# Composing two dense weight matrices into one product, and adding the dense input on VectorE, in a four-layer graph network

## The edit

In the dense stream, wd1 and wd2 are composed once, in the preparation, into w12; the second layer multiplies y1t by w12, so that t2d, its transposes and its copies t2t go away. The variance of the first product is taken by ScalarE straight from PSUM, with the mean's column put into wd1. The product with the identity that added xt in "w2" becomes a VectorE addition ("ux"), after which ScalarE and VectorE do the PReLU from SBUF. In the link stream, "spr" loses its one-column matmuls (8 per tile in pass 4, 4 in passes 5 and 6) and reads a selector copy made by ScalarE ("selm"), now in all of passes 4 to 6. The layer norms of passes 3 and 4 take their sums from the residual addition and from ScalarE squares ("sqv") instead of bn_stats. The link rings own, sf and z get one slot more, and many durations in the planner are changed.

```diff
...
-            add(("T", "w2", d), 2.75, [("V", "h0", d), ("V", "h1", d)], h=c, bank="ring", emptied=[("S", f"nr{c}", d), ("V", f"yb{c}", d)])
-            add(("S", "nr", d), 0.68, [("T", f"w2{c}", d), ("T", "l11", d - 2), ("T", "y1r1", d - 2)], h=c)
-            add(("V", "yb", d), 0.75, [("S", f"nr{c}", d)], h=c)
+            add(("T", "w2", d), 1.85, [("V", "h0", d), ("V", "h1", d)], h=c, bank="ring", emptied=[("V", f"ux{c}", d)])
+            add(("V", "ux", d), 0.75, [("T", f"w2{c}", d), ("T", "l11", d - 2), ("T", "l21", d - 2), ("T", "y1r1", d - 2)], h=c)
+            add(("S", "nr", d), 0.75, [("V", f"ux{c}", d), ("T", "w21", d)], h=c)
             add(("T", "y1r", d), 0.6, [("V", "yb", d)], h=c, bank="ring", emptied=[("V", f"bny{c}", d)])
             add(("V", "bny", d), 0.8, [("T", f"y1r{c}", d), ("V", "mo", d - 1)], h=c)
...
-    both = {"got": Ring(4, 0, stop), "own": Ring(2, 0, stop), "s8": Ring(2, 0, stop), "sf": Ring(3, 0, stop), "res": Ring(3, 0, stop)}
+    both = {"got": Ring(4, 0, stop), "own": Ring(3, 0, stop), "s8": Ring(2, 0, stop), "sf": Ring(4, 0, stop), "res": Ring(3, 0, stop)}
     small = both | {"tab": Ring(2, ng, 2 * ng), "rec": Ring(2, 0, ng)}
-    large = both | {"tab": Ring(2, b, stop), "rec": Ring(2, b, stop), "xo": Ring(2, b, stop), "xl": Ring(1, b, stop), "z": Ring(2, b, stop)}
+    large = both | {"tab": Ring(2, b, stop), "rec": Ring(2, b, stop), "xo": Ring(2, b, stop), "xl": Ring(1, b, stop), "z": Ring(3, b, b + ng)}
     return small, large
...
-                put(("G", "rs", q), 1.05, here("Vst") + [("S", "norm", q - 2)] * (i >= 2))
+                put(("S", "sqv", q), 2.1, total + [("V", "sv", q - 2)] * (i >= 2))
+                put(("V", "sv", q), 0.2, here("Ssqv") + [("V", "sh", q - 2)] * (i >= 2))
+                put(("G", "rs", q), 1.05, here("Vsv") + [("S", "norm", q - 2)] * (i >= 2))
                 put(("V", "sh", q), 0.2, here("Grs"))
-                put(("S", "norm", q), 2.36, here("Vsh"))
+                put(("S", "norm", q), 2.1, here("Vsh"))
...
-                put(("T", "spr", q), 1.2 if p == HOPS else 0.6, here("Vmax", "Ssel"), bank="ring", emptied=here("Vspr"))
+                put(("T", "spr", q), 1.8 if p == HOPS else 1.0, here("Vmax", "Sselm"), bank="ring", emptied=here("Vspr"))
...
                     eng.wait_ge(at("v_out"), ev_no[f"h{f}", d])
                 o = free_bank(eng, name, d)
                 for f in range(2):
-                    T.matmul(o, w2[:, f, h * P:(h + 1) * P], h_t[:, d % 2, f, :], start=(f == 0), stop=False)
-                T.matmul(o, ident[:], xt[:, d % 2, h, :], start=False, stop=True).then_inc(at("t_fill"), 1)
+                    i = T.matmul(o, w2[:, f, h * P:(h + 1) * P], h_t[:, d % 2, f, :], start=(f == 0), stop=(f == 1))
+                i.then_inc(at("t_fill"), 1)
...
-            elif kind == "t2t":
-                for c in range(2):
-                    eng.wait_ge(at("v_out"), ev_no[f"t2{c}", d])
-                turn_rows(eng, name, d, h, t2d)
             elif kind == "l2":
-                for c in range(2):
-                    eng.wait_ge(at("s_out"), ev_no[f"t2t{c}", d])
-                half_product(eng, name, d, h, t2t, wd2)
+                eng.wait_ge(at("d_yb"), 2 * d + 2)
+                half_product(eng, name, d, h, y1t[:, d % 2], w12)
             elif kind == "t3t":
-                for c in range(2):
-                    eng.wait_ge(at("v_out"), ev_no[f"t3{c}", d])
+                eng.wait_ge(at("d_t3"), 2 * d + 2)
                 turn_rows(eng, name, d, h, t3d[:, d % 3])
...
             elif name == "spr":
+
                 eng.wait_ge(at("v_out"), ev_no["max", q])
+                eng.wait_ge(at("l_sm"), j + 1)
                 o = free_bank(eng, name, q)
+                w = 2 * g.heads if p == HOPS else g.heads
                 for k in range(K):
-                    c = slice(k * g.heads, (k + 1) * g.heads)
-                    T.matmul(o[:, c], sf_[:, k * P:(k + 1) * P], fm[:, par, c], start=True, stop=(p != HOPS))
                     if p == HOPS:
 
-                        T.matmul(o[:, c], lgt[0:g.heads, par, k * P:(k + 1) * P], ident[0:g.heads, 0:g.heads], start=False, stop=True)
-                        T.matmul(o[0:1, 2 * hk + k * g.heads:2 * hk + (k + 1) * g.heads], col0[:, k, i:i + 1],
-                                 by_chunk(rec_of(q), recv_w)[:, k, FEAT:recv_w], start=True, stop=True)
-                    m = T.matmul(o[0:1, hk + k * g.heads:hk + (k + 1) * g.heads], col0[:, k, i:i + 1], fm[:, par, c], start=True, stop=True)
+                        T.matmul(o[:, k * w:(k + 1) * w], sm[:, par, k * P:(k + 1) * P], by_chunk(rec_of(q), recv_w)[:, k, recv_w - w:recv_w], start=True, stop=False)
+                        m = T.matmul(o[:, k * w:(k + 1) * w], lgt[0:g.heads, par, k * P:(k + 1) * P], ident[0:g.heads, 0:w], start=False, stop=True)
+                    else:
+                        m = T.matmul(o[:, k * w:(k + 1) * w], sm[:, par, k * P:(k + 1) * P], fm[:, par, k * w:(k + 1) * w], start=True, stop=True)
                 m.then_inc(at("t_fill"), 1)
...
             elif name[:2] == "nr":
-                o = filled_bank(eng, f"w2{h}", d)
-                if d >= 2:
-                    eng.wait_ge(at("t_fill"), max(fill_no["l11", d - 2], fill_no["y1r1", d - 2]) + 1)
-                S.activation(y1t[:, d % 2, h, :], o, ACT.Relu, bias=nb2[:, h:h + 1], scale=-1.0).then_inc(at("d_nr"), 1)
-            elif name[:3] == "t2t":
-                if d >= 1:
-                    eng.wait_ge(at("t_fill"), fill_no["l21", d - 1] + 1)
-                turned(eng, name, d, t2t[:, h, :])
+
+                eng.wait_ge(at("v_out"), ev_no[f"ux{h}", d])
+                eng.wait_ge(at("t_fill"), max(fill_no["w20", d], fill_no["w21", d]) + 1)
+                S.activation(h_t[:, d % 2, h, :], y1t[:, d % 2, h, :], ACT.Relu, bias=nb2[:, h:h + 1], scale=-1.0).then_inc(at("d_nr"), 1)
...
+            elif name in ("sq20", "sq21"):
+                eng.wait_ge(at("d_bq"), 2 * d + h + 1)
                 eng.wait_ge(at("d_sums"), d + 3)
-                square_sums(eng, name, d, t2d, 0, 1.0 / 16)
+                o = filled_bank(eng, f"l1{h}", d)
+                squares_free(eng, name, d)
+                for k in (2 * h, 2 * h + 1):
+                    i = S.activation(squares[:, k, 0:FEAT - 1], o[:, (k % 2) * FEAT:(k % 2 + 1) * FEAT - 1], ACT.Square, scale=1.0 / 16, accum_out=d_acc[:, 0, k:k + 1])
...
             elif name == "selm":
+
                 eng.wait_ge(at("l_sf"), q + 1)
-                if i >= 2:
-                    eng.wait_ge(at("t_fill"), max(fill_no[n, q - 2] for n in ("zq0", "zq1")) + 1)
-                for k in range(K):
-                    m = S.mul(sm[:, par, k * P:(k + 1) * P], sf_of(q)[:, k * P:(k + 1) * P], lastc[:, k, i:i + 1])
-                m.then_inc(at("l_sm"), 1)
+                if q - HOPS * ng >= 2:
+                    eng.wait_ge(at("t_fill"), fill_no["spr", q - 2] + 1)
+                else:
+                    eng.wait_ge(at("l_es"), ng)
+                to_sm, sel = (v.rearrange("p (k m) -> p k m", k=K) for v in (sm[:, par, :], sf_of(q)))
+                if p == HOPS:
+                    for k in range(K):
+                        S.mul(to_sm[:, k, 1:P], sel[:, k, 1:P], lastc[:, k, i:i + 1])
...
+            for c in range(2):
+                V.tensor_scalar(wd1[:, c, 0:FEAT - 1], wd1[:, c, 0:FEAT - 1], last_w[:, c:c + 1], None, ALU.add)
+            V.tensor_copy(wd1[:, :, FEAT - 1], bias_w[:])
+            eng.wait_ge(at("w_pe"), 7)
+            V.tensor_copy(w12[:], bank(2).rearrange("p (c f) -> p c f", c=2))
+            V.tensor_copy(c2[:], bank(3)[:, 0:FEAT])
...
-            elif name in ("yb0", "yb1"):
-                eng.wait_ge(at("d_nr"), 2 * d + h + 1)
-                here = y1t[:, d % 2, h, :]
-                V.scalar_tensor_tensor(here, here, oma[:, 0:1], filled_bank(eng, f"w2{h}", d), ALU.mult, ALU.add).then_inc(at("v_out"), 1)
+            elif kind == "ux":
+                eng.wait_ge(at("s_out"), ev_no[f"xt{h}", d])
+                o = filled_bank(eng, f"w2{h}", d)
+                if d >= 2:
+                    eng.wait_ge(at("t_fill"), max(fill_no[n, d - 2] for n in ("l10", "l11", "l20", "l21", "y1r0", "y1r1")) + 1)
+                V.tensor_tensor(y1t[:, d % 2, h, :], o, xt[:, d % 2, h, :], ALU.add).then_inc(at("v_out"), 1)
             elif name == "yb":
                 for f in range(2):
-                    eng.wait_ge(at("v_out"), ev_no[f"yb{f}", d])
-                    eng.wait_ge(at("s_out"), ev_no[f"xt{f}", d])
-                    V.scalar_tensor_tensor(y1t[:, d % 2, f, :], y1t[:, d % 2, f, :], b2c[:, f:f + 1], xt[:, d % 2, f, :], ALU.add, ALU.add).then_inc(at("d_yb"), 1)
+                    here = y1t[:, d % 2, f, :]
+                    eng.wait_ge(at("d_nr"), 2 * d + f + 1)
+                    V.scalar_tensor_tensor(here, h_t[:, d % 2, f, :], oma[:, 0:1], here, ALU.mult, ALU.add).then_inc(at("d_yw"), 1)
```

(113 more changed lines are left out.)

245 lines of the change are left out of this document (119 added, 126 removed).

## The computation

```python
edge_index = jnp.stack([src, dst])
x = _layernorm(x + _L0_gnn_ref(x, edge_index, W1, b1, W2, b2, a))            # two hypergraph convolutions, PReLU
x = _layernorm(x + _L1_gnn_ref(x, src, dst, W_s, b_s, W_r, b_r, a_w, a_b))   # GATv2, 8 heads of 32
x = _layernorm(x + _L2_gnn_ref(x, edge_index, W, att_src, att_dst, bias, Wp, bp))  # GAT, 4 heads of 32, projection
x = _layernorm(x + _L3_gnn_ref(x, edge_index, W, att_src, att_dst, bias))    # GAT, 4 heads of 64, relu, L2 norm
...
# a node whose only edge is its self loop gets attention weight 1, so its layers are:
#   L0: h = prelu(x @ W1 + b1, a); prelu(h @ W2 + b2 + x, a)
#   L1: x @ W_s + b_s        L2: (x @ W + bias) @ Wp + bp        L3: relu(x @ W + bias), normalised
```

## The kernel as it stood

| | before |
|---|---|
| median of 3 runs | 6987.79 us (6983.35 to 6995.7) |
| profiled execution, own time | 7024.81 us |
| profiled execution, span | 7021.7 us |
| TensorE (PE) busy | 5667.4 us, 81% |
| VectorE (DVE) busy | 4528.4 us, 64% |
| ScalarE (ACT) busy | 3686.6 us, 53% |
| GpSimd (POOL) busy | 3000.6 us, 43% |
| DMA, mean | 132 GB/s |

### Profiler output for the unedited kernel

How to read it: one execution, slowest core, us unless ns; L and a number is a source line. 1 busy time by engine, 2 the same in 40 slices (tenths; PEclk the granted TensorE clock), 3 DMA queues, 4 the chain that set the end, 5 groups by cost and what they waited for, 6 DMA issues and landing times. The chain is left out here.

```text
span 7021.7 us, 98841 instructions
## 1 busy us (share of the span) xinstructions
PE 5667.4 (81%) x26448; PEld 4212.8 (60%) x26448; DVE 4528.4 (64%) x12189; ACT 3686.6 (53%) x11047; POOL 3000.6 (43%) x2581
## 2 busy tenths in 40 slices
PE   2477777799999999888889889888899999655554
PEld 1345555576776667666666666666677777433333
DVE  7344444445445658788886787778677777666665
ACT  0255555566668885555554444444555555544444
POOL 1455555422224435555534545444222222356564
PEclk7788888899999999999998888888999999655555
DMA  1144444433335654444433444333333333333332
GB/s 49 51 139 134 139 133 153 154 117 129 125 114 191 203 186 169 172 166 165 163 139 125 138 142 142 132 131 110 111 127 126 124 129 113 101 111 111 114 119 81
DMA packets 362743, 926.00 MB, mean 132 GB/s; under 512 B 66872, under 2 KB 140715, under 8 KB 362198
## 3 DMA queue, kind: packets, MB, share of 16 engines
q1 hardware_dynamic: 271078, 702.73, 28.9%
q0 software_dynamic: 91120, 216.96, 10.4%
HBM read 568.39 MB, written 361.72 MB: 132 GB/s over the span
## 5 line engine op out<-in xcount | busy, mean ns | idle before, releaser
L2137 POOL DMA_INDIRECT got<-hop,end_i x600 | 625.9, 1043 | 1038.7 <-PE psum L990 742.3
L2137 POOL DMA_INDIRECT got<-tab,end_i x600 | 652.2, 1087 | 744.2 <-PE psum L1097 578.3
L1097 PE MATMUL psum<-got,sf 128*128 128x264 f32 (+2 forms) x1200 | 485.3, 495 | 360.8 <-DVE got L1874 265.5
L990 PE MATMUL psum<-got,sf 128*128 128x256 f32 x1600 | 528.7, 414 | 222.8 <-ACT got L1244 136.2
L1097 PEld LDWEIGHTS psum<-got,sf 128*128 128x128 f32 x1200 | 245.1, 244 | 512.8 <-DVE got L1874 353.7
L1244 ACT COPY got<-psum 1x256 f32<-1x256 f32 x796 | 282.3, 355 | 488.2 <-PE psum L990 333.7
L990 PEld LDWEIGHTS psum<-got,sf 128*128 128x128 f32 x1600 | 304.4, 205 | 376.5 <-issue 263.6
L912 PE MATMUL psum<-xt,w 128*128 128x512 f32 x784 | 403.5, 642 | 105.0 <-ACT xt L1125 87.4
L933 PE MATMUL psum<-h_t,w 128*128 128x512 f32 x784 | 383.8, 613 | 56.4 <-issue 56.4
L899 PE MATMUL psum<-wd,y1t 128*128 128x256 f32 x1568 | 403.3, 403 | 23.0 <-DVE h_t L1646 22.3
L899 PE MATMUL psum<-wd,t2t 128*128 128x256 f32 x1568 | 393.2, 396 | 29.8 <-DVE h_t L1646 28.7
(11 more groups left out here) (413 smaller groups left out, 15604.1 us busy)
## 6 DMA issues: line engine op xcount, KB each, us to landing
own<-hop SPq DMA_DIRECT2D x150, 512.0 KB
x_t<-res SPq DMA_DIRECT2D x150, 512.0 KB
xo<-x_t SPq DMA_DIRECT2D x150, 512.0 KB
hop<-res SPq DMA_DIRECT2D x100, 512.0 KB
x_in<-in_x SPq DMA_DIRECT2D x98, 512.0 KB
out<-hd SPq DMA_DIRECT2D x98, 512.0 KB
tab<-tab SPq DMA_DIRECT2D x50, 536.0 KB
own<-tab SPq DMA_DIRECT2D x50, 536.0 KB
```

Of the source, the lines that this page charges most:

```text
L990: T.matmul(o, sf_of(q)[:, k * P:(k + 1) * P], got_of(q)[:, k * FEAT:(k + 1) * FEAT], start=(p < 3), stop=True).then_inc(at("l_agg"), 1)
L1097: T.matmul(bank(3 + k % 2)[:, 0:g.ext], sf_[:, k * P:(k + 1) * P], got_of(q)[:, k * g.width:k * g.width + g.ext], start=True, stop=True).t ...
L2137: eng.indirect_dma_start(out=dst, out_offset=None, in_=table, in_offset=bass.IndirectOffsetOnAxis(ap=idx, axis=0), bounds_check=rows_ - 1, ...
```

## Expected

The prediction took TensorE to bound most of about 1200 to 6000 us, and a latency chain the last pass. It counted 70% of 450 us, 315 us, as gained: 6988 - 315 is about 6673 us, range 6450 to 6890 us.

## On the chip

Run time went down by 5.3%.

The changed kernel takes 6612.1 us (median, 6602.0 to 6623.2) against 6988.4 us for the kernel before on the same chip. The ratio is 0.9466, with a 95% interval of 0.9449 to 0.9483: 373 us less at the scale of 6988 us. 6673 us was forecast.

A forecast was written before the change was run, and what follows sets the result against it.

The forecast's parts named there:

- TensorE bounds the stretch with dense work: From about 1200 to 6000 us: the kernel is bound mostly by TensorE, busy 577 and 516 of 600 us in two windows.
- 450 us of TensorE time: Dense stretch: identity products and transposes 336 us over 98 tiles, one-column matmuls 78 us in pass 4, 39 us in pass 5.
- The 70%: Dense stretch: share of the 450 us counted as gained, given VectorE at 77% and the link chain's own latency.
- the term of 315 us: Dense stretch: the gain counted, 70% of 450 us of TensorE time, taken from 6988 us.
- the last pass keeps its chain and gives nothing: Last pass, link stream alone at half clock, a chain of latencies: no gain counted.
- VectorE has room at 77%: Passes 3 and 4, a follow-up's theory: at 77 to 82% busy, four bn_stats put back cost less than 60 us.
- netted VectorE's gains and losses to about nothing: VectorE: about 200 us more from dense tiles, some 170 us net less from bn_stats dropped in 100 link tiles.
- The other side: Passes 3 to 5: link stream, not TensorE, sets the time; longer chain ends near 7080 us; chance of slower 0.08.

## Review

### Why the prediction was right, and where it was not

**TensorE's time was the main cause, and not the only limit.** The prediction said that TensorE bounds the stretch with dense work, where it is busy 86 to 96% of the time. With the removed TensorE work put back into the changed kernel as overwritten products, and nothing else changed, it took 6900.1 us, 307 us more than the change at equal scale, of the 373 us that the change brought. This is the main cause: the merged layer, the dropped identity product and the dropped one-column matmuls took some 390 of the 397 us that TensorE lost, and a microsecond put back cost 0.79 us by the ratios, 0.71 us by the traces. But work put on VectorE cost as much or more, as said below, so that TensorE alone does not bound the stretch. What the two runs price is work in chains that other engines wait for; none put work on an engine outside such a chain.

**The sum was near by errors that cancel.** It counted 450 us of TensorE time before the last pass's stores and took 70% of it, 315 us. The dropped groups were sized rightly: in the kernel before they are busy 202 us (identity products), 126 us (transposes) and 120 us (one-column matmuls up to there). But their records overlap those of their neighbours, and the engine's busy time up to the first scatter fell by 329 us. The 70% was a guess that held in this stretch: 342 us put back there moved the first scatter by 237 us, 0.69 for each. So the term of 315 us should have been some 230 us. The first scatter came 289.5 us earlier all the same; the other 60 us were not traced to a cause, and some 30 of them can be the profiled execution of the kernel before, which took 36 us more than its median. And the 118 us of the shorter scatter phase stood at nothing in the sum. That the total came within 61 us of the measured one is in part luck.

**The step that failed is "the last pass keeps its chain and gives nothing".** Its scatter phase went from 876 to 758 us. The prediction did not price the third own-row buffer (a buffer for the rows of a link tile's own nodes), although it is part of the change, and it left out the four one-column matmuls per tile that go in this pass too, 35 us of busy time in the kernel before. With two own-row buffers instead of three the changed kernel took 6695.2 us, 89 us more at equal scale, and the phase took 853 us. The last pass's tile is a chain between VectorE, TensorE, ScalarE and GpSimd; with three own-row buffers the end of each tile is laid over the start of the next (49 of 49 pairs of tiles, 25 with two buffers, 26 in the kernel before). In 600 us of this phase VectorE waited 50.5 us for the aggregation before, 46.9 us with two buffers, and 31.4 us with three. Its wait for the spread, the product that lost the small matmuls, fell from 58.0 to 15.1 us, was 14.2 us with two buffers, and 32.9 us with the small matmuls and the rest of TensorE's work put back: that part is the matmuls', not the buffer's. Putting all the removed TensorE work back lengthened the phase by 39 us. The two gains overlap: both undone at once gave 867 us, 109 of the 118 us.

The buffer goes with the merge: t2d and its transpose, which went, took 4 KB of each partition apiece, and an own-row buffer takes 4 x 268 x 4 bytes, 4.2 KB. By the sizes in the two kernels, the arrays that stay allocated take 205.8 KB of a partition before and 206.7 KB after; with a third own-row buffer the kernel before would need 210.0 KB. That it does not fit, and what the buffer would give there, no run shows.

**"VectorE has room at 77%" did not hold for the work that was tried.** Putting four bn_stats per link tile back on VectorE in the two passes that had lost them added 113 us to its busy time and cost 160 us. They stand in the tile's own chain, and ScalarE's wait for the operation behind them grew from 169 to 286 us; so the room may have been there for work that nobody waits for, which no run shows. TensorE's granted clock fell with it from 0.89 to 0.85 in the second of the two passes, and the same TensorE instructions were busy 995 instead of 947 us. The prediction netted VectorE's gains and losses to about nothing, and the busy time bears that out (4528 to 4545 us), so the error did not show in the total. Undoing VectorE's addition of the dense input, with the identity product back on TensorE, relieves VectorE of 126 us, gives TensorE 195 us, and costs 108 us by the ratio, 139 us by the traces: the exchange was a gain.

The Trainium skill, Perfetto Trace Analysis, section "Identifying the Most-Contended Engine", says to optimize the engine with the highest occupancy first, and warns that matmul busy time does not tell how close TensorE is to its peak, for which it names the share of weight loads. By matmul busy time these traces agree: TensorE had 81% in the kernel before, VectorE 64%, and TensorE's time paid. By the weight loads TensorE had 60%, less than VectorE; and work put back on VectorE cost as well.

**The rest.** With TensorE's work put back and two own-row buffers the changed kernel took 0.9952 of the kernel before (0.9934 to 0.9970). So 34 us are left for everything else: the layer norm moved from VectorE to ScalarE, the other rings, the longer sums, and the planner's durations. Those durations alone, in the kernel before, cost 83 us. How the 34 us divide was not settled.

**The other side did not come.** The prediction feared that dense tiles merely end sooner and the link stream sets the time. The opposite happened: the link stream now begins the last pass at 5459 us, 562 us earlier than before, and waits 273.6 us there for the dense output. With two own-row buffers it begins at 5679 us and waits 26.3 us, so 220 of the 562 us are the third buffer's.

### What to carry to other kernels

Where the engines' orders are fixed and two streams are interleaved, the busy share alone does not say which time is free: here work put back cost 0.7 to 0.8 us for each us on TensorE, at 80% busy, and more than its own time on VectorE, at 69%, since it stood in a chain that another engine waits for. Count what an engine's busy time will lose, not the sum of the dropped groups: here 448 us of groups were 329 us of the engine. Memory that a removed step frees is part of its worth: look for the ring whose depth keeps tiles from overlapping, as here, where taking one buffer away cost 89 us. After such a change look at the waits where the streams meet: 273.6 us of the faster stream now stand there, and whether the dense stream can use them is untested.

### What was not expected of the hardware

A VectorE that holds a pass up can cost TensorE busy time too. With four bn_stats per link tile put back on VectorE, pass 4 had the same instructions on TensorE, but the granted clock fell from 0.89 to 0.85, and their busy time rose by 47 us while the pass became 97 us longer. In pass 3 the clock fell from 0.95 to 0.94, and the busy time rose by 21 us. That the clock makes the difference is read from the two falling together: 995 to 947 us is 1.05, and 0.89 to 0.85 is 1.05. The products with the identity show how far one instruction's time varies in the kernel before (ns, least, median and most):

```profile
L934 PE MATMUL psum<-xt,ident x392: 592/592/1061, 129.3 to 5997.5; 128*128 128x512 f32 x196
```

The same instruction takes 592 ns for most, and 1061 ns at the slow end. The Trainium skill, TensorE: Matmul & The Clock Gate, section "Part 1: The HAM clock gate", says that the clock is either 1.2 or 2.4 GHz and nothing between. By that, 0.89 and 0.85 are mixes of the two over the pass; the two durations are a factor of 1.79 apart, near the factor of two but not at it.

The changed durations in the planner made the kernel before 1.2% slower: there, new numbers alone did not give a better order.
